# Moving the norm and the routing logits of an expert layer into the cross attention before it

### What is the reference?

```python
x = x + _L0_xattn_ref(_layernorm(x), ctx_1024, ctx_1024, mask, w_q, w_k, w_v, w_o)
x = x + _L0_ffn_ref(_layernorm(x), Ws, bs, W1, b1, W2, b2)

def _L0_ffn_ref(x, Ws, bs, W1, b1, W2, b2):
    ...
    xf = x.reshape(N, D)
    route_prob = softmax(xf @ Ws + bs, axis=-1).T      # 8 experts
    route_vals, routes = top_k(route_prob, k)          # k = N / 8
    xin = xf[routes]
    h = gelu(einsum('ekd,edf->ekf', xin, W1) + b1[:, None, :])
    out = einsum('ekf,efd->ekd', h, W2) + b2[:, None, :]
    out = out * route_vals[..., None]
    ...
```

### Which lines change?

The cross attention now norms the sums where they lie in `xout` (LN3, RS3, LN4), stores the normed rows (ST3), transposes them (T3, copied by CX), and makes the logits (LG) and adds their bias (LB), for each unit of two blocks. The logits stay in SBUF for the routing, which begins at the softmax; its constants are loaded while the softmax and the search run. The routing weights and bias are loaded with the attention's weights. T3 and LG take turns in the two PSUM banks that the other projections use. The plan of the first cross attention is a new order throughout.

```diff
 CROSS_PLANS = {
     "project": (
-        "S1-1 C03-2 X10-1 X01-1 T13-2 B00-1 LDM OH0-2 C13-2 LDR1-2 V2-2 OL0-2 V3-2 E00-1 B10-1 S2-1 E10-1 X11-1 T00-1 "
...
+        "ST0-2 LN3-2 RS3-2 T02-1 KE X13-1 MK B13-1 E03-1 LN4-2 QE T3-2 LN1+1 C02-1 LDR1-1 S0 LDC+2 T12-1 VP ST3-2 "
+        "C12-1 T03-1 S1 X00 E13-1 X10 B00 C03-1 T13-1 E00 C13-1 VE S2 B10 OR0-1 X01 X11 X02 B01 OH0-1 ST1-2 E10 OL0-1 "
+        "V2-1 V3-1 T00 CX-2 LG-2"),
...
+                    elif name == "ST3":
+                        wait(sp, s_ln3, U.nth())
+                        sp.dma_start(token_rows(xn_out, U.first(2), 2), xn3[:, :, :]).then_inc(s_st3, 16)
...
+                    elif name == "RS3":
+                        wait(pool, s_var3, U.nth())
+                        wait(pool, s_ln3, U.nth(ago=1))
+                        nc.gpsimd.tensor_tensor(rstd3[:, :], var3[:, :], power[:, :], ALU.pow).then_inc(s_rstd3, 1)
...
+                    elif name == "T3":
+                        t = bank(name, U)
+                        wait(pe, s_ln3, U.nth())
+                        transposes(t, xn3, U).then_inc(s_t3, 1)
+                    elif name == "LG":
+                        t = bank(name, U)
+                        wait(pe, s_cx, U.nth())
+                        for b in range(2):
+                            for c in range(DC):
+                                mm = nc.tensor.matmul(t[:, n_exp * b:n_exp * b + n_exp], xn3T[:, c, P * b:P * b + P], ws[:, c, :],
+                                                      start=(c == 0), stop=(c == DC - 1))
+                        mm.then_inc(s_lg, 1)
...
+                    elif name == "CX":
+                        wait(act, s_t3, U.nth())
+                        wait(act, s_lg, U.nth(ago=1))
+                        nc.scalar.activation(flat(xn3T), m_ps[bank_of("T3", U)][:, :], ACT.Copy).then_inc(s_cx, 1)
...
+                    elif name == "LN3":
+                        hold(s_xo, U.nth(2, 1))
+                        for b in range(2):
+                            ins = nc.vector.bn_stats(stats3[:, b, :], xout[b][:, :])
...
+                        nc.vector.tensor_scalar_add(var3[:, :], mv3[:, :, 1], EPS).then_inc(s_var3, 1)
+                    elif name == "LN4":
+                        wait(dve, s_rstd3, U.nth())
+
+                        wait(dve, s_t3, U.nth(ago=1))
+                        wait(dve, s_st3, U.nth(ago=1) * 16)
+                        for b in range(2):
+                            ins = nc.vector.tensor_scalar(xn3[:, b, :], xout[b][:, :], mv3[:, b, 0:1], rstd3[:, b:b + 1],
+                                                          ALU.subtract, ALU.mult)
+                        ins.then_inc(s_ln3, 1)
+                    elif name == "LB":
+                        wait(dve, s_lg, U.nth())
+                        nc.vector.tensor_tensor(logit[:, bass.ds(U.first(2), 2), :], m_ps[bank_of("LG", U)][:, 0:2 * n_exp].rearrange("p (b e) -> p b e", b=2),
+                                                bs[:, :].unsqueeze(1).to_broadcast([P, 2, n_exp]), ALU.add).then_inc(s_lb, 1)
...
-def route_phase(nc, x_in, xn_out, ident, ws_in, bs_in, const, prob, index, value, n_exp, cap):
...
+def route_phase(nc, ident, const, logit, prob, index, value, n_exp, cap):
```

More of the change, by code:

```diff
@@ L241, with cross_phase @@
 }
-def cross_phase(nc, tag, kind, x_in, x_out, ctx_in, mask_in, ident, w, qmask):
+def cross_phase(nc, tag, kind, x_in, x_out, ctx_in, mask_in, ident, w, qmask, follow=None):
     project = kind == "project"
@@ L268, in cross_phase @@
     plan = [parsed(word) for word in CROSS_PLANS[kind].split()]
-    reader = {"LNT": "XL" if project else "QE", "CT": "CL" if project else "KE", "QP": "QE", "KP": "KE", "VP": "VE", "WO0": "XO0", "WO1": "XO1"}
+    reader = {"LNT": "XL" if project else "QE", "CT": "CL" if project else "KE", "QP": "QE", "KP": "KE", "VP": "VE", "WO0": "XO0", "WO1": "XO1", "T3": "CX", "LG": "LB"}
     users = [(name, lag) for name, lag in plan if name in reader]
@@ L341, in cross_phase @@
         s_var, s_rstd, s_ln, s_mkd = sem("variances_made"), sem("rstd_made"), sem("norms_made"), sem("masks_converted")
+        if project:
+            ws, bs, logit, xn_out = follow
+            n_exp = ws.shape[2]
+            xn3 = sb("xn3", [P, 2, D])
+            xn3T = sb("xn3T", [P, DC, 2 * P])
+            stats3, mv3, var3, rstd3 = sb("stats3", [P, 2, 6]), sb("mv3", [P, 2, 2]), sb("var3", [P, 2]), sb("rstd3", [P, 2])
+            s_var3, s_rstd3, s_ln3, s_st3 = sem("sum_variances_made"), sem("sum_rstd_made"), sem("sum_norms_made"), sem("sum_norms_stored")
+            s_t3, s_cx, s_lg, s_lb, s_stat3 = sem("sums_transposed"), sem("sums_copied"), sem("logits_made"), sem("logits_biased"), sem("sum_statistics_chain")
         s_zero, s_one, s_pow = sem("value_zeros_set"), sem("ones_set"), sem("power_set")
@@ L384, in emit @@
                         sp.dma_start(token_rows(x_out, U.first(2) + b, 1).rearrange("p b c -> p (b c)"), xout[b][:, :]).then_inc(s_out[b], 16)
+                    elif name == "ST3":
+                        wait(sp, s_ln3, U.nth())
+                        sp.dma_start(token_rows(xn_out, U.first(2), 2), xn3[:, :, :]).then_inc(s_st3, 16)
                 run_plan(sp, emit, plan, UNITS)
+                if project:
+                    sp.wait_ge(s_st3, 16 * UNITS)
                 for b in range(2):
@@ L431, in _ @@
             def _(pe):
+                readers = {"XL": s_xl, "CL": s_cl, "QE": s_q, "KE": s_k, "VE": s_v}
                 def bank(name, U):
@@ L439, in bank @@
                         else:
-                            wait(pe, {"XL": s_xl, "CL": s_cl, "QE": s_q, "KE": s_k, "VE": s_v}[by], U.nth(ago=ago))
+                            wait(pe, (readers[by] if by in readers else {"CX": s_cx, "LB": s_lb}[by]), U.nth(ago=ago))
                     return m_ps[bank_of(name, U)]
@@ L617, in emit @@
                         nc.vector.tensor_scalar_add(var[:, :], mv[:, :, 1], EPS).then_inc(s_var, 1)
+                    elif name == "LN3":
+                        hold(s_xo, U.nth(2, 1))
+                        for b in range(2):
+                            ins = nc.vector.bn_stats(stats3[:, b, :], xout[b][:, :])
+                        ins.then_inc(s_stat3, 1)
+                        hold(s_stat3, U.nth(2))
+                        for b in range(2):
+                            ins = nc.vector.bn_aggr(mv3[:, b, :], stats3[:, b, :])
+                        ins.then_inc(s_stat3, 1)
+                        hold(s_stat3, U.nth(2, 1))
+                        nc.vector.tensor_scalar_add(var3[:, :], mv3[:, :, 1], EPS).then_inc(s_var3, 1)
[3 more added lines that the diff above has]
+                        wait(dve, s_st3, U.nth(ago=1) * 16)
+                        for b in range(2):
+                            ins = nc.vector.tensor_scalar(xn3[:, b, :], xout[b][:, :], mv3[:, b, 0:1], rstd3[:, b:b + 1],
[5 more added lines that the diff above has]
+                                                bs[:, :].unsqueeze(1).to_broadcast([P, 2, n_exp]), ALU.add).then_inc(s_lb, 1)
                     elif name == "MK":
@@ L1337, in _ @@
                 run_units(dve, emit, kinds, pre, first, body, turns, last, [])
-def route_phase(nc, x_in, xn_out, ident, ws_in, bs_in, const, prob, index, value, n_exp, cap):
-    Q = 4
-    NX = 4
-    NU = NB // Q
+def route_phase(nc, ident, const, logit, prob, index, value, n_exp, cap):
     E = n_exp
@@ L1360, in route_phase @@
         sb, pb, sem = ph.sb, ph.pb, ph.sem
-        ws = sb("ws", [P, DC, E])
-        bs = sb("bs", [P, E])
         low = sb("lower", [P, P], BF16)
@@ L1369, in route_phase @@
         chain_mask = sb("chain_mask", [P, E, NB])
[L1370 to L1378, removed]
@@ L1379, in route_phase @@
         tps = [pb(f"t{c}") for c in range(DC)]
         lps = [pb(f"l{u}") for u in range(2)]
[L1382 to L1401, removed]
@@ L1404, in kinds @@
[L1404 to L1477, removed]
-                        wait(pe, s_lc, wk.count(k, -1))
-                        for b in range(Q):
-                            for c in range(DC):
-                                mm = nc.tensor.matmul(lps[u][:, E * b:E * b + E], xnT[u][:, c, b, :], ws[:, c, :],
-                                                      start=(c == 0), stop=(c == DC - 1))
-                        mm.then_inc(s_l, 1)
-                    ran(wk, s)
-                run_units(pe, emit, kinds, *program(True))
-            @block.scalar
-            def _(act):
-                def emit(wk, s):
-                    k = s[0]
-                    if k == "T":
-                        for c in range(DC):
-                            act.wait_ge(s_t, wk.count(k, 0, 2) + (c + 1))
-                            nc.scalar.activation(xnT[s[1]][:, c, :, :].rearrange("p b t -> p (b t)"), tps[c][:, :], ACT.Copy).then_inc(s_tc, 1)
-                    ran(wk, s)
-                run_units(act, emit, kinds, *program(False))
```

(64 more changed lines are left out.)

### What did one profiled run look like?

One profiled execution on the slowest core, in us unless ns is written; L12 is line 12 of the kernel. 1 busy time (PEld: TensorE's weight loads), 2 busy tenths in 40 slices (PEclk: granted clock), 3 DMA queues, 4 the chain that ended last, 5 costly groups with the idle time before them and its releaser, 6 DMA issues. The chain is left out here.

```text
span 4677.7 us, 113482 instructions
## 1 busy us (share of the span) xinstructions
PE 4271.4 (91%) x39303; PEld 3779.4 (81%) x39304; DVE 3164.5 (68%) x11534; ACT 2182.3 (47%) x5451; POOL 1537.8 (33%) x1546
## 2 busy tenths in 40 slices
PE   4999999999799999737999786999979999999999
PEld 4999999999688888626888676888868888888887
DVE  4555555555477777465777586999967777777776
ACT  2656665665477776101222243888843333323232
POOL 2222222222355555202665354888830000000000
PEclk9999999999899999556999898999989999999999
DMA  2000000000122221401332221222220000000000
GB/s 75 23 26 20 20 24 24 20 20 21 51 62 61 61 61 48 149 1 58 94 86 52 60 67 63 72 79 80 68 76 19 12 17 10 19 10 19 10 14 10
DMA packets 192363, 206.11 MB, mean 44 GB/s; under 512 B 18304, under 2 KB 180496, under 8 KB 192016
## 3 DMA queue, kind: packets, MB, share of 16 engines
q1 hardware_dynamic: 172656, 160.84, 11.4%
q0 software_dynamic: 19456, 41.96, 3.6%
HBM read 144.01 MB, written 58.72 MB: 43 GB/s over the span
## 5 line engine op out<-in xcount | busy, mean ns | idle before, releaser
L407 POOL TENSOR_TENSOR xattn_prob<-xattn_prob,xattn_nmax 128x512 f32<-128x512 f32 x512 | 528.9, 1050 | 314.4 <-DVE xattn_nmax L587 314.4
L587 DVE CUSTOM_DVE_ANT_0 xattn_prob<-xattn_s,xattn_maskadd 128x128 f32<-128x128 f32 x2048 | 453.7, 284 | 21.6 <-PE xattn_s L464 10.4
L874 ACT ACTIVATE attn_prob<-attn_prob,attn_nmax 128x128 f32<-128x128 f32 x1024 | 397.1, 397 | 17.8 <-DVE attn_nmax L914 17.8
L2304 ACT ACTIVATE moe_hT<-moe_h 128x512 fp32r<-128x512 f32 x272 | 171.9, 632 | 494.3 <-DVE moe_h L2391 494.3
L2406 DVE SCALAR_TENSOR_TENSOR moe_acc<-moe_d,moe_comb,moe_acc 128x256 f32<-128x256 f32 x960 | 396.7, 475 | 0.0
L548 ACT ACTIVATE xattn_probT<-xattn_t 128x512 f32<-128x512 f32 x512 | 306.1, 598 | 188.5 <-PE xattn_t L472 184.4
L772 POOL TENSOR_TENSOR attn_prob<-attn_prob,attn_rinv 128x512 f32<-128x512 f32 x256 | 259.7, 1041 | 400.2 <-DVE attn_rinv L920 400.2
L2264 PE MATMUL moe_d<-moe_wdown_high,moe_hT 128*128 128x256 f32 x1088 | 314.1, 289 | 32.9 <-DVE moe_acc L2406 31.6
L538 ACT ACTIVATE xattn_prob<-xattn_prob 128x512 f32<-128x512 f32 x512 | 322.3, 630 | 26.0 <-POOL xattn_prob L407 26.0
L472 PE MATMUL xattn_t<-ident,xattn_prob 128*128 128x128 f32 x2048 | 324.7, 281 | 4.9 <-ACT xattn_probT L548 4.5
L2393 DVE TENSOR_TENSOR moe_hT_lo<-moe_h,moe_hT 128x512 fp32r<-128x512 f32 x272 | 188.4, 692 | 189.8 <-ACT moe_hT L2304 189.8
(11 more groups left out here) (353 smaller groups left out, 13429.2 us busy)
## 6 DMA issues: line engine op xcount, KB each, us to landing
xattn_cs<-ctx SPq DMA_DIRECT2D x64, 256.0 KB, 3.1
x_after_xattn<-xattn_xout SPq DMA_DIRECT2D x128, 128.0 KB, 2.0
expert_w_full<-L_ffn_W SPq DMA_DIRECT2D x16, 1024.0 KB, 6.5
attn_xs<-x SPq DMA_DIRECT2D x32, 256.0 KB, 2.7
attn_xres<-x SPq DMA_DIRECT2D x64, 128.0 KB, 2.1
x_after_attn<-attn_xout SPq DMA_DIRECT2D x64, 128.0 KB, 1.7
xattn_xs<-x_after_attn SPq DMA_DIRECT2D x32, 256.0 KB, 3.2
xattn_maskraw<-mask_Bx1xSxS_ik SPq DMA_DIRECT2D x64, 128.0 KB, 2.5
```

What stands on the lines that cost most here:

```text
L407: nc.gpsimd.tensor_tensor(prob[g][:, hs, :], prob[g][:, hs, :], nmax[g][:, hs].unsqueeze(2).to_broadcast([P, 4, P]), ALU.subtract).then_in ...
L587: nc.vector.tensor_tensor_reduce(out=prob[g][:, head, :], in0=s_ps[g % 2][head // 4][:, P * (head % 4):P * (head % 4) + P], in1=maskadd[u] ...
L874: nc.scalar.activation(prob[g][:, head, :], prob[g][:, head, :], ACT.Exp, scale=-1.0, bias=nmax[g][:, head:head + 1], accum_out=rsum[g][:, ...
```

### What were the times without the change?

| what | before |
|---|---|
| time, median of 3 (lowest to highest) | 4678.58 us (4677.4 to 4682.27) |
| the profiled execution: its time, its span | 4679.38 us, 4677.7 us |
| mean granted TensorE clock of the span | 0.951 |
| PE busy over the span | 4271.4 us (91%) |
| DVE busy over the span | 3164.5 us (68%) |
| ACT busy over the span | 2182.3 us (47%) |
| POOL busy over the span | 1537.8 us (33%) |

### What was expected?

The prediction took TensorE to bound the cross attention and latencies between engines the routing. Its sum, 4678.6 - 112 + 47 + 6, gave about 4620 us, 8 times in 10 between 4596 and 4652.

### What happened to the run time?

The kernel now needs 1.0% less time.

| what | before | after |
|---|---|---|
| time, median | 4678.28 us (4677.4 to 4682.27) | 4631.93 us (4630.25 to 4638.97) |
| ratio after to before, 95% interval | | 0.9899 [0.9887, 0.9911] |
| the profiled execution: its time, its span | 4679.38 us, 4677.7 us | 4630.25 us, 4628.6 us |
| mean granted TensorE clock | 0.951 | 0.961 |

The change gains 46 us, about 1%; the predicted time was 4620 us, 12 us lower than the one measured.

A forecast was written before the change was run, and what follows sets the result against it.

The forecast's parts named there:

- What bounds the cross attention: Cross attention, steady stretch: TensorE sets the pace, busy 100.00 of 100 us at the full clock.
- VectorE close behind it: Cross attention: VectorE gains some 2.3 us per unit, from 79% to about 86% of a longer period, still behind TensorE.
- The price of a unit: Cross attention on TensorE: each unit costs 1.45 us more, all lengthening the period; 32 units cost 47 us.
- four transposes at 0.44: Cross attention on TensorE: four transposes of a normed unit take 0.44 us from start to start.
- the logits at 0.87: Cross attention on TensorE: eight weight loads for a unit's logits at the full clock, estimated at 0.87 us.
- changing over at 0.15 us: Cross attention on TensorE: changing over costs about 0.15 us per unit.
- The ends: End of the cross attention: the last unit's norm, transpose and logits, with nothing left to hide them, add about 6 us.
- The loads of the constants: Routing stage: the constants' loads lie beneath the search; no time was added for them.
- The step that failed: Whole kernel: 112 us of routing removed, 47 and 6 us added in the cross attention, giving about 4620 us.
- The rival: Cross attention: waits through VectorE at 86% stall TensorE each period, 4 us a unit, about 4700 us; slower had chance 0.05.

### Why was the prediction right, and where it was 12 us off?

**The main cause.** The kernel became 46 us faster because a stage of 112.5 us went off the path (from the routing's first load at 1878.00 to the softmax at 1990.45) and the cross attention, which took over its work, grew by 53.4 us only, 46.4 of them as 32 periods of 20.76 in place of 19.31 us; a period is the loop's turn for one unit of two blocks. It also began 0.6 us later, so that the gain at the softmax is 58.45 us. About 9 us of it were lost again behind the softmax, 7.6 of them in the last stage, whose code did not change.

**What bounds the cross attention: right, by a quarter of a microsecond.** The prediction had TensorE as the bound, since it was busy 100.00 of 100 us, and VectorE close behind it. With the vector work of the norm left out, VectorE fell from 88 to 79 of 100 us and the period stayed at 20.75 us. With the order of work of the kernel before, and the new operations put into it by hand at places where their inputs were ready, TensorE was again busy 100.00 of 100 us at 20.55 us a period. VectorE came closer than forecast: 88.6 of 100 us (354.25 of 400) where the prediction said about 86; its own terms, 79.01% of 19.31 us and 2.3 us more in a period of 20.76 us, give 84.6, and the vector work grew by 3.1 us. With one of four transposes and two of eight logit instructions left to TensorE, a wait for VectorE's bias addition held the period at 20.50 us. The weight loads alone would not have told the bound: their share was 89.39 of 100 us both in the kernel before, with TensorE busy 100.00, and after, with 98.90; it was 84.87 where TensorE idled 4.8 of 100 us (the new order without the added work). The Trainium skill, page "Perfetto Trace Analysis", section "Identifying the Most-Contended Engine", says that matmul busy time is no good measure of how close TensorE is to its roofline and asks for the share of the weight loads, beside that of the peak arithmetic; in this case the share of the weight loads shows the large idle time and not the small one.

**The price of a unit: the size right by luck, its make-up only in part.** The prediction put four transposes at 0.44, the logits at 0.87 and changing over at 0.15 us, 1.45 together, and the period grew by 1.45 us. But TensorE's own part is 1.24 us: so much was the price where TensorE stayed full (20.55 against 19.31 us in the order of before), and so much, 1.23 us, is left in the changed kernel when its 0.21 us of idle time are taken from 1.45. Start to start the parts take 0.53 and 0.82 us in the changed kernel. The 0.21 us are TensorE's wait, in every period, for one copy of VectorE that frees a shared bank (4.1 us in 19 stops in 400 us), and they come with the new order, on which the prediction put no price. That order by itself, with nothing added, took 20.36 us a period, with 0.74 us of waiting for the same copy, and made the kernel 4715.4 us, 36 us slower than before. So the sum met its mark although one term was 0.2 us too dear and another was missing. In the changed kernel the cost is not additive either: with that little of the added TensorE work left, TensorE's busy time fell by 0.76 us a period (worked out from 395.89 and 386.12 of 400 us busy) and the period by only 0.26 us, because TensorE then stood 0.47 us for the bias of the logits.

**The ends: right.** "About 6 us" for the last unit's norm, transposes and logits: from the last sum to the end of the stage it was 5.4 us more, and outside the 32 periods 7.0 us in all, with some 2 us between two executions. The loads of the constants did lie beneath the search: from the softmax to the first ranking of the selected rows it was 70.7 us before (1990.45 to 2061.1) and after (1932.00 to 2002.7).

**The step that failed.** The sum "4678.6 - 112 + 47 + 6" carries the gain at the softmax, 59 us, unchanged to the end. The gain at the softmax was 58.45 us, 56.7 us were left at the first load of the last stage, and 49.1 at the last store of the output. The medians are 46.4 us apart and the two profiled executions 49.1, so another 2.8 of the 12 us lie between executions and in no stage. The last stage itself took 1275.4 us in place of 1267.8, and 1274.4 in another execution of the same kernel, while five other builds with the same code in that stage took 1268.0 to 1271.5 us in one execution each. As far as so few executions can show it, it belongs to the build, and a term for it was missing in the sum; a build's share in an untouched loop could not be read from the trace of before.

What the stage lost can be read. In stretches of 3 us over the whole stage TensorE stood idle 58.3 us before and 64.1 after, and a clock below 1.00 cost it 14.0 us before and 15.5 after (the lost share times 3 us, summed): 5.8 and 1.5 us, together 7.3 of the 7.6. Without idle time and lost clock the stage is 1195 to 1197 us in all eight traces, whatever the build. Most of the added idle time is longer waiting for VectorE's accumulation, 3.6 us in the stage's loop; 1.6 us more are three stops for which the trace shows no wait. TensorE's waits for VectorE in that loop (sum in us, times, longest), before (3590 to 4451 us):

```profile
PE moe_d L2264 <- DVE moe_acc L2406: 20.2, 47, 0.8
```

After (3533 to 4401 us):

```profile
PE moe_d L2151 <- DVE moe_acc L2293: 23.8, 48, 0.8
```

The lost clock is one more stretch at the lower level, behind a stop at the loop's turn. TensorE's timeline in the last stage, after:

```profile
3755.86 0.49 PE L2140 MATMUL moe_g<-moe_xnT_hi,moe_wgate_high 128*128 128x512 f32 x1 [1.99 <-issue]
3756.18 0.40 PE L2140 MATMUL moe_g<-moe_xnT_lo,moe_wgate_high 128*128 128x512 f32 x1
3756.42 0.39 PE L2140 MATMUL moe_g<-moe_xnT_hi,moe_wgate_low 128*128 128x512 f32 x1
...
3757.10 0.61 PE L2140 MATMUL moe_g<-moe_xnT_hi,moe_wgate_low 128*128 128x512 f32 x1
3757.51 0.63 PE L2140 MATMUL moe_u<-moe_xnT_hi,moe_wup_high 128*128 128x512 f32 x1
```

The 3 us that follow: busy us of TensorE, of its weight loads, VectorE, ScalarE and GpSimd, then the granted clock, the share of the DMA engines and GB/s:

```profile
3757.30:3760.30 3.00, 3.00 (x9) 2.32 (x9) 0.00 (x0) 0.60 (x1) 0.00 (x0) 0.50 0.01 3
```

After a stop of 1.99 us the matmuls of 512 columns first start 0.23 to 0.24 us apart (3756.18 to 3756.42), as elsewhere in this loop; from 3757.10 on they start 0.41 us apart and more, at a granted clock of 0.50, the 1.2 GHz level, until about 3760.5. The same turn of the kernel before had a stop of 2.31 us and no such fall, so the stop alone does not decide it. Such a fall came twice in the loop after and once before, and cost 1.6 to 1.7 us each time. It does not make a build slow by itself: the kernel of 4614.2 us, with the order of before, had two as well, and its last stage took 1268.2 us. Why TensorE waits longer for VectorE in this build stays open.

**The rival.** The prediction's way to the slower side was a chain of waits through VectorE, in order, that makes TensorE wait in each period. In the changed kernel it happened only in small, with 0.21 us a period, but it is real: with the order of before and the bias addition put ahead of a reciprocal on VectorE, VectorE stood 1.09 us for the logits, TensorE up to 1.4 us for what hung on it, a period took 22.12 us and the kernel 4661.8 us. With the logits, the bias and GpSimd's power for the norm at other places, and nothing else changed, a period took 20.55 us and the kernel 4614.2 us. The Trainium skill, page "TensorE: Matmul & The Clock Gate", section "Architectural detail: the array is 16× 32×32, not 1× 128×128", states that "ACT/DVE are strict FIFO"; the trace agrees, as the reciprocal behind the addition started only at 1607.07, after the 1.09 us, though the matmuls that it reads had ended at 1604.20.

### What carries over to other kernels?

Work that is moved out of a stage bound by latencies into a loop with a full engine cost, in this case, what it took on that engine, at that stage's clock (1.24 us a unit, 40 us in all, for a stage of 112 us), once each new wait stood where its input was already there: three words of the order, moved together, were worth 47.6 us. Taking work off the full engine again gave back little, since a wait for the next engine lay just beneath: ask what the engine would stand for then. A new order that comes with a change is a change of its own; run it without the addition, and the addition in the old order, before the gain is put down to either. A sum that ends at the stage at hand can be some microseconds off the whole: here an untouched loop did not keep its time from build to build.

### What was not expected of the hardware?

The untouched last stage took 1267.8 to 1275.4 us by build, 0.6%, with two executions of one build 1.0 us apart; TensorE's idle time and lost clock make up nearly all of the difference. Logits with 8 columns cost TensorE 0.82 us for eight instructions at the granted clock of 1.00 (the 2.4 GHz level) in the cross attention, against 3.49 us for sixteen at the 0.50 (the 1.2 GHz level) of the old routing stage: 0.10 and 0.22 us each, so that even matmuls of 8 columns, with their weight loads, took about half the time at the upper level.
